# Vision tower with integer attention: probabilities from one bit operation, bf16 differences, moved routing constants, fillers on TensorE

## The edit

The differences of the scores from their row's largest go to a bf16 tile of their own, and the clamp, the quotient and the remainder read that tile. The rounded ratio is no longer clamped from above, and it is scaled by a constant 2^112 times larger, so that what must be masked overflows. The exponent's bits are then taken and inverted, and the operation that masked and wrote bf16 is gone: the probabilities are read as the upper halves of the 32-bit words, and the factor 2^111 comes in with the copies of the turned probabilities. The sign of the row sums is no longer turned, and the factor 0.5 on the scale goes. Five constants of the routing are computed behind the last copy of probabilities. TensorE gets 36 fillers ahead of the ninth group of values, 12 ahead of the first turn of probabilities and 12 ahead of the first products.

```diff
--- before.py
+++ after.py
@@ -19,7 +19,8 @@
 QEPS = 1.1920928955078125e-07
 LN_EPS = 1e-5
 INV_255 = float(np.float32(1.0) / np.float32(255.0))
-FOUR_THIRDS = float(np.float32(4.0) / np.float32(3.0))
+P_LOW = 111
+FOUR_THIRDS = float(np.float32(4.0) / np.float32(3.0)) * 2.0 ** (P_LOW + 1)
 EXP_MASK = 0x7F800000
 
 
@@ -124,7 +125,8 @@
         assert SW * 3 <= RC and SW <= B * M // 2 * 40 // 64
         soft, soft_i = ([part(area_c if i < 3 else area_a, SW * (i % 3), [L, N], dt) for i in range(4)]
                         for dt in (F32, I32))
-        probs = part(area_a, RA, [NG * 2, M], BF16)
+        xi = part(area_a, RA, [L, N], BF16)
+        probs = part(area_a, 0, [NG * 2, M, 2], BF16)
         probs_t = part(area_a, RA + SW // 2, [NG * 2, R], BF16)
         o_q = part(area_c, 0, [2, T], BF16)
         o_v = part(area_a, 0, [2, T])
@@ -288,7 +290,8 @@
 
             blocks, bank = PT[n]
             return copy(probs_t[0:M, blocks[0]:blocks[-1] + 1, :],
-                        bank_b(bank)[0:M, 0:len(blocks) * 128].rearrange("p (a r) -> p a r", r=128)[:, :, 0:R])
+                        bank_b(bank)[0:M, 0:len(blocks) * 128].rearrange("p (a r) -> p a r", r=128)[:, :, 0:R],
+                        2.0 ** P_LOW)
 
         K_HEADS, V_HEADS = 4, (3, 4)
 
@@ -432,10 +435,10 @@
         def _(pe):
             pe.wait_ge(consts, CONSTS)
 
-            def warm(n):
+            def warm(n, bank=WARM_BANK):
 
                 for _ in range(n):
-                    pe.matmul(ps[:, WARM_BANK, 0:128], ones_b[:, :], ones_b[:, :], start=True, stop=True)
+                    pe.matmul(ps[:, bank, 0:128], ones_b[:, :], ones_b[:, :], start=True, stop=True)
 
             warm(36)
             def turn_weights(k):
@@ -592,6 +595,8 @@
             for g in range(2):
                 pe.wait_ge(v_exp_t_ready_a, g + 1)
                 for b0 in range(0, B, VB):
+                    if n == 8:
+                        warm(36, 0)
                     if n >= 3:
                         pe.wait_ge(v_exp_ready, n - 2)
                     for b in range(b0, min(b0 + VB, B)):
@@ -606,7 +611,7 @@
                 blocks, bank = PT[n]
                 for i in blocks:
                     mm = pe.transpose(bank_b(bank)[0:M, (i - blocks[0]) * 128:(i - blocks[0]) * 128 + R],
-                                      probs[0:R, i, :], identb[0:R, 0:R])
+                                      probs[0:R, i, :, 1], identb[0:R, 0:R])
                 mm.then_inc(pt_psum, 1)
 
 
@@ -617,10 +622,12 @@
                                    start=True, stop=True)
                 return mm
 
+            warm(12, 0)
             pe.wait_ge(v_exp_ready, NV)
             pe.wait_ge(p_ready, 1)
             turn_probs(0)
             turn_probs(1)
+            warm(12, 0)
             pe.wait_ge(pt_ready_a, 2)
             attend(0, 0, B // 2).then_inc(av_psum, 1)
             pe.wait_ge(p_ready, 2)
@@ -1028,9 +1035,8 @@
             v.wait_ge(attn_scaled, 1)
             then(v.tensor_scalar(row_max[0:R], row_max[0:R], q_a[2][0:R], None, ALU.min))
             LH = L // 2
-            V_, XI, _, W_ = soft
+            V_, E_, Y0, W_ = soft
             VI, _, QQ, WI = soft_i
-            _, E_, Y0, _ = soft
 
             def half(ap, i):
                 return ap[0:R, i * LH:(i + 1) * LH, :]
@@ -1041,18 +1047,18 @@
             for i in range(2):
 
                 v.wait_ge(attn_scaled, i + 2)
-                then(v.scalar_tensor_tensor(out=half(V_, i), in0=half(V_, i), scalar=q_a[2][0:R], in1=bc(row_max, i),
+                then(v.scalar_tensor_tensor(out=half(xi, i), in0=half(V_, i), scalar=q_a[2][0:R], in1=bc(row_max, i),
                                             op0=ALU.min, op1=ALU.subtract))
-                v.tensor_scalar(half(XI, i), half(V_, i), x0_30[0:R], None, ALU.max).then_inc(xi_ready, 1)
+                v.tensor_scalar(half(xi, i), half(xi, i), x0_30[0:R], None, ALU.max).then_inc(xi_ready, 1)
             for i in range(2):
                 v.wait_ge(q_ready, i + 1)
 
-                then(v.scalar_tensor_tensor(out=half(XI, i), in0=half(QQ, i), scalar=x0_pos[0:R], in1=half(XI, i),
+                then(v.scalar_tensor_tensor(out=half(xi, i), in0=half(QQ, i), scalar=x0_pos[0:R], in1=half(xi, i),
                                             op0=ALU.mult, op1=ALU.add))
                 if i == 0:
 
                     v.wait_ge(v_psum, 40 // VB)
-                then(v.scalar_tensor_tensor(out=half(W_, i), in0=half(XI, i), scalar=pol[0:R, 1:2], in1=half(XI, i),
+                then(v.scalar_tensor_tensor(out=half(W_, i), in0=half(xi, i), scalar=pol[0:R, 1:2], in1=half(xi, i),
                                             op0=ALU.add, op1=ALU.mult))
                 v.wait_ge(power_ready, i + 1)
                 v.scalar_tensor_tensor(out=half(E_, i), in0=half(W_, i), scalar=pol[0:R, 2:3], in1=half(V_, i),
@@ -1061,16 +1067,6 @@
             for i in range(2):
                 n = mark(v.tensor_reduce(row_sum[0:R, i * LH:(i + 1) * LH], half(E_, i), AX.X, ALU.add))
             v.wait_ge(vec, n)
-            then(v.tensor_scalar(row_sum[0:R], row_sum[0:R], -1.0, None, ALU.mult))
-
-            mark(v.tensor_tensor(before[:, :, :], e_idx[:, 0, :].unsqueeze(1).to_broadcast([128, E, E]),
-                                 e_idx[:, 0, :].unsqueeze(2).to_broadcast([128, E, E]), ALU.is_lt))
-
-            hi, mid, lo = (ws_part[:, :, :, q] for q in range(3))
-            then(v.tensor_copy(hi, ws_sb[:, :, :]))
-            then(v.tensor_tensor(ws_rest[:, :, :], ws_sb[:, :, :], hi, ALU.subtract))
-            then(v.tensor_copy(mid, ws_rest[:, :, :]))
-            mark(v.tensor_tensor(lo, ws_rest[:, :, :], mid, ALU.subtract))
             for G0, G1 in P_PARTS:
 
                 l = slice(2 * HG * G0, 2 * HG * G1)
@@ -1080,14 +1076,10 @@
                 then(v.scalar_tensor_tensor(out=w, in0=w, scalar=2.0, in1=y0, op0=ALU.subtract, op1=ALU.mult))
                 then(v.tensor_tensor(w, w, row_sum[0:R, l].unsqueeze(2).to_broadcast([R, l.stop - l.start, N]), ALU.mult))
 
-                then(v.tensor_scalar(w, w, 1048576.0, MAGIC, ALU.min, ALU.add))
-                then(v.tensor_scalar(w, w, MAGIC, FOUR_THIRDS, ALU.subtract, ALU.mult))
-
-                then(v.tensor_scalar(wi, wi, EXP_MASK, EXP_MASK, ALU.bitwise_and, ALU.bitwise_xor))
-                v.scalar_tensor_tensor(out=probs[0:R, 2 * G0:2 * G1].rearrange("p a (h m) -> p (a h) m", m=N),
-                                       in0=w, scalar=2.0 ** -14, in1=w, op0=ALU.is_ge, op1=ALU.mult).then_inc(p_ready, 1)
-
-            mark(v.tensor_scalar(a_mul, q_y[0], 0.5, None, ALU.mult))
+                then(v.tensor_scalar(w, w, MAGIC, MAGIC, ALU.add, ALU.subtract))
+                then(v.tensor_scalar(w, w, FOUR_THIRDS, None, ALU.mult))
+                v.tensor_scalar(wi, wi, EXP_MASK, EXP_MASK, ALU.bitwise_and, ALU.bitwise_xor).then_inc(p_ready, 1)
+
             then(v.memset(stat[:, :, :], 0.0))
 
             def attended(g, t):
@@ -1097,12 +1089,20 @@
 
             attended(0, 0)
             v.wait_ge(pt_psum, 4)
-            probs_out(v.tensor_copy, 3).then_inc(pt_ready_v, 1)
+            probs_out(lambda out, in_, scale: v.tensor_scalar(out, in_, scale, None, ALU.mult), 3).then_inc(pt_ready_v, 1)
+            mark(v.tensor_tensor(before[:, :, :], e_idx[:, 0, :].unsqueeze(1).to_broadcast([128, E, E]),
+                                 e_idx[:, 0, :].unsqueeze(2).to_broadcast([128, E, E]), ALU.is_lt))
+
+            hi, mid, lo = (ws_part[:, :, :, q] for q in range(3))
+            then(v.tensor_copy(hi, ws_sb[:, :, :]))
+            then(v.tensor_tensor(ws_rest[:, :, :], ws_sb[:, :, :], hi, ALU.subtract))
+            then(v.tensor_copy(mid, ws_rest[:, :, :]))
+            mark(v.tensor_tensor(lo, ws_rest[:, :, :], mid, ALU.subtract))
             attended(1, 0)
             attended(0, 1)
             attended(1, 1)
             over_all(8, 3)
-            scales(q_o, a_mul)
+            scales(q_o, q_y[0])
             upper(q_o, 3)
             v.tensor_scalar(proj_scale[h96], w_scale[h96, 6:8], q_o[0][h96], None, ALU.mult).then_inc(proj_scale_ready, 1)
             then(v.memset(qi_t[h96, :, T:NT * 128], 0.0))
@@ -1433,9 +1433,8 @@
                          bank_b(5 + n % 3)[0:M, 0:m * HALF].rearrange("p (b c) -> p b c", c=HALF)).then_inc(v_exp_ready, 1)
 
             LH = L // 2
-            V_, XI, _, _ = soft
+            V_, E_, Y0, _ = soft
             VI, _, QQ, _ = soft_i
-            _, E_, Y0, _ = soft
             sv = ps[0:R, 0:5, 0:4 * M].rearrange("p b (l m) -> p b l m", m=N)
 
             v3 = V_[0:R].rearrange("p (b l) m -> p b l m", b=5)
@@ -1452,7 +1451,7 @@
             v_out(1)
             for i in range(2):
                 act.wait_ge(xi_ready, i + 1)
-                act.activation(QQ[0:R, i * LH:(i + 1) * LH], XI[0:R, i * LH:(i + 1) * LH], ACT.Identity,
```

(43 more changed lines are left out.)

## The computation

```python
def int_log_softmax(x, scale):
    x_int = x / scale
    x_int = x_int - x_int.max(axis=-1, keepdims=True)
    x0, n = (-0.6931, 30)
    x0_int = jnp.floor(x0 / scale)
    x_int = jnp.maximum(x_int, n * x0_int)
    q = jnp.floor(x_int / x0_int)
    r = x_int - x0_int * q
    ...
    z = r * (r + b_int) + c_int
    exp_int = jnp.clip(jnp.floor(z * jnp.exp2(n - q)), 0.0, None)
    exp_sum = exp_int.sum(axis=-1, keepdims=True)
    sm = jnp.round(exp_sum / exp_int)
    big = jnp.floor(jnp.log2(sm))
    big = jnp.where(sm - jnp.exp2(big) >= jnp.exp2(big - 1.0), big + 1.0, big)
    mask = big >= float(2 ** BITS_S)                 # BITS_S = 4
    qlog = jnp.clip(big, 0.0, float(2 ** BITS_S - 1))
    return jnp.where(mask, 0.0, jnp.exp2(-qlog))
...
attn, s_attn = fq_act(attn)
attn = int_log_softmax(attn, s_attn)
o = jnp.einsum('bhnm,bhmd->bhnd', attn, v)
o = o.transpose(0, 2, 1, 3).reshape(B, N, C)
o, _ = fq_act(o)
```

## Baseline

| what | value |
| --- | --- |
| time, median of 3 (lowest to highest) | 262.32 us (262.0 to 263.14) |
| the profiled execution: time, span | 262.76 us, 261.0 us |
| TensorE busy, weight loads busy | 195.2 us, 176.3 us |
| VectorE busy, ScalarE busy | 168.3 us, 115.0 us |
| mean granted clock of TensorE | 0.785 |
| granted clock by 40ths of the span, 78 to 157 us | 0.5 throughout |
| the 28 fillers ahead of the scatter (line 438) | 162.22 to 165.37 us |
| transposes of the values between 115 and 121 us (line 598) | 54, from 115.17 to 120.08 us |

### Its profile

How to read it: one execution, slowest core, us unless ns; L and a number is a source line. 1 busy time by engine, 2 the same in 40 slices (tenths; PEclk the granted TensorE clock), 3 DMA queues, 4 the chain that set the end, 5 groups by cost and what they waited for, 6 DMA issues and landing times.

```text
span 261.0 us, 4399 instructions
## 1 busy us (share of the span) xinstructions
PE 195.2 (75%) x1523; PEld 176.3 (68%) x1524; DVE 168.3 (64%) x439; ACT 115.0 (44%) x158; POOL 43.3 (17%) x64
## 2 busy tenths in 40 slices
PE   3899776969969944237963232988799999999990
PEld 3799753645668944236961132987799999999990
DVE  0286856796879989999967998942344444344221
ACT  1459082774588799997106420005221322222210
POOL 8301021000000000000000003581113213113112
PEclk9999975986965555555555555799999999999997
DMA  6979999920000000000007400024300000000000
GB/s 251 328 203 217 209 222 301 328 87 0 3 0 1 3 0 0 0 3 0 3 0 233 135 0 3 32 77 121 122 3 18 21 15 6 1 15 15 30 5 0
DMA packets 15519, 19.64 MB, mean 75 GB/s; under 512 B 1319, under 2 KB 13288, under 8 KB 15248
## 3 DMA queue, kind: packets, MB, share of 16 engines
q1 hardware_dynamic: 12944, 17.00, 23.8%
q0 software_dynamic: 1184, 1.69, 2.0%
q10 hardware_dynamic: 1376, 0.75, 1.1%
HBM read 16.14 MB, written 4.03 MB: 77 GB/s over the span
## 4 chain that ended last, share of the span: by engine, by line
PE 51%; DVE 19%; ACT 15%; DMA 5%; issue 5%; POOL 3%; DVEq 0%; POOLq 0%; ACTq 0%
PE ps L707 14%; PE ps L718 11%; PE ps L534 7%; PE ps L481 5%; PE ps L615 4%; ACT area_d L1432 4%; DMA area_a<-in_x_dram 3%; POOL slots L412 2%; PE ps L582 2%; ACT area_c L1352 2%; PE ps L469 2%; DVE area_c L298 2%; ACT area_c L1356 2%; DVE small L885 2%; DVE area_a L957 2%
## 5 line engine op out<-in xcount | busy, mean ns | idle before, releaser
L707 PE MATMUL ps<-area_a 96*128 96x128 f32 (+1 forms) x384 | 45.7, 274 | 1.2 <-issue 0.7
L707 PEld LDWEIGHTS ps<-area_a 96*128 96x128 f32 (+1 forms) x384 | 44.2, 191 | 1.7 <-issue 1.0
L718 PE MATMUL ps<-w_sb,area_a 128*128 x192 | 33.7, 326 | 0.0
L718 PEld LDWEIGHTS ps<-w_sb,area_a 128*128 128x128 f32 x192 | 30.9, 190 | 0.0
L534 PE MATMUL ps<-area_c,w_t 96*96 96x512 bf16 (+1 forms) x108 | 23.6, 388 | 6.7 <-DVE area_c L879 6.7
L1520 ACT ACTIVATE area_a<-ps 128x768 f32<-128x768 f32 x16 | 13.0, 810 | 35.3 <-PE ps L707 35.3
L422 POOL DMA_INDIRECT out_dram<-area_a x16 | 17.7, 1104 | 62.2 <-DVE area_a L1246 62.2
L1241 DVE TENSOR_TENSOR area_a<-ps,area_c 128x192 f32<-128x192 f32 x16 | 5.7, 357 | 29.5 <-PE ps L718 29.5
L598 PE MATMUL ps<-identb,area_a 96*102 96x96 bf16 x128 | 12.4, 288 | 15.9 <-ACT area_d L1432 13.7
L534 PEld LDWEIGHTS ps<-area_c,w_t 96*96 96x96 bf16 x108 | 12.6, 146 | 17.1 <-DVE area_c L879 7.5
L598 PEld LDWEIGHTS ps<-identb,area_a 96*102 96x102 bf16 x128 | 11.5, 204 | 16.8 <-ACT area_d L1432 14.0
(11 more groups left out here) (233 smaller groups left out, 359.6 us busy)
## 6 DMA issues: line engine op xcount, KB each, us to landing
w_sb<-in_L_ffn_W_dram SPq DMA_DIRECT2D x2, 2304.0 KB
w_sb<-in_L_ffn_W_dram SPq DMA_DIRECT2D x6, 768.0 KB, 11.7
area_a<-in_x_dram SPq DMA_DIRECT2D x2, 1536.0 KB, 10.2
slots<-area_c SPq DMA_DIRECT2D x1, 1568.0 KB, 8.1
area_a<-slots SPq DMA_DIRECT2D x1, 1176.0 KB, 8.3
area_c<-in_L_ffn_b_dram SPq DMA_DIRECT2D x1, 768.0 KB, 8.9
area_d<-in_L_tok_W_dram ACTq DMA_DIRECT2D x1, 576.0 KB, 10.4
area_d<-in_L_attn_w_qkv_dram SPq DMA_DIRECT2D x1, 432.0 KB, 9.6
```

The source lines that it names most:

```text
L707: mm = pe.matmul(ps[:, 2 * k + f // 3, (f % 3) * 128:(f % 3 + 1) * 128], w1_tile[k][0:p, c, f * 128:(f + 1) * 128], xg_t[k][0:p, c, :], st ...
L718: mm = pe.matmul(ps[:, 4 + k, 0:C], h_t[k][:, f, :], w2_sb[:, bass.ds(e, 1), f, :], start=f == 0, stop=f == FC - 1)
```

## Expected

Between 98 and 137 us three engines were taken to set the end in turn, with TensorE setting it in the attention products. The terms -0.35 - 3.6 + 1.1 = -2.85 us gave 259.5 us, range 257.9 to 263.3.

## On the chip

Faster: a run takes 1.1% less time than it did.

The changed kernel took 260.02 us in the median of 4 executions (259.73 to 264.21), the kernel before 262.73 us; the ratio is 0.9894 with a 95% interval of 0.9856 to 0.9932. The profiled execution has a span of 258.2 us, before it was 261.0 us, and a mean granted clock of 0.817, before 0.785. A median counts all executions, while a ratio and its interval leave out the slow ones, those over 1.5% above their kernel's fastest; of the profiled executions only that of the kernel before with the fillers alone is a slow one.

A forecast was written before the change was run, and what follows sets the result against it.

The forecast's parts named there:

- The products at the higher clock: TensorE's 128 attention products: if 60 fillers release the clock for most, 54 ns each in place of 82, 3.6 us gained.
- The removed masking operation: Last VectorE operation of each probabilities part, 1.22 us in the first, ahead of waits other engines set: counted as nothing.
- The moved routing constants: Five routing operations of about 0.22 us each move into the products' reductions, where VectorE comes to be the bound: +1.1 us.
- The bf16 differences: Clamp of the score differences on VectorE, 0.75 us, about half gone on bf16; ScalarE starts its chain 0.35 us earlier.
- The way to the other side: Clock falls back before the products, the last 12 fillers delay them about 0.3 us, moved operations cost 1.1 us: 263.4 us.

## Looking back

### Why the forecast of 259.5 us came out near, and its terms did not

**The main cause.** The changed kernel measured 260.02 us against 262.73, and the cause of what is the change's own is TensorE's clock: with the fillers it rises from 0.50 to 1.00 for the first products of attention. The changed work is timed from one join to another, that is, between two GpSimd operations over the partitions: the join of the scores' extremes ahead of it and the join of the products' extremes behind it. With the 60 fillers taken out, this stretch grew from 42.48 to 43.78 us, and the first 32 products took 2.73 us in place of 1.77. The 43.51 us of the kernel before show that the rest of the change gains nothing there by itself. In two profiles the changed kernel gains 1.03 and 1.90 us in this stretch. The remaining 1.77 us between the two profiles of the first comparison are not shown to be the change's: 1.14 us came ahead of it and 0.63 us behind it, in code that is the same. A second profile of the changed kernel reached the first join at 93.73 us and not at 92.37, while the two of the kernel before reached it at 93.51 and 94.04, and a second profile of the kernel before took 123.34 us behind the second join, as the changed kernel did (123.35). In 12 further executions it took 260.98 us against 262.47 of the kernel before, ratio 0.9955 (0.9922 to 0.9988).

**The products at the higher clock: the mechanism right, the size wrong.** The forecast put 54 ns for a product in place of 82, without saying where the 54 came from, and, supposing the clock up for most of the 128, a gain of 3.6 us. A product did take 50 to 55 ns (32 in 1.61 to 1.77 us). The share was the mis-sized step: the clock rose at about 112.5 us, nine microseconds ahead of the products, and fell at about 122.8 us, when 1.3 us of products, some 24 of them at 53 ns, were done. In the other profile it fell 2.3 us into them. The changed kernel's first 32 products ran at 1.00 in part and the next 64 took 5.26 us, as before the change. By the stretch with and without fillers the term is 1.30 us, or 2.16 us by the changed kernel's second profile. "The fillers release the clock" and "the clock is up for the work that needs it" are two steps; the forecast took the second from the first, under an "if".

**The edges move.** In two profiles of the changed kernel the clock rose at about 112.5 and 114.9 us and fell at 122.8 and 125.1; counted from the first join, it rose 20.2 and 21.2 us behind it and fell 30.4 and 31.4 us behind it. The Trainium skill, page "TensorE: Matmul & The Clock Gate", section "What's actually happening", says that the point at which the clock rises differs from run to run of one kernel. These two profiles agree.

**The removed masking operation: not nothing.** The forecast gave no gain for the VectorE operation that masked the probabilities and wrote them as bf16 (1.22 us in the first of three parts), since ScalarE and TensorE set the time there. While the clock is at 0.50 the runs agree: without the fillers the rest of the change, this removal included, gained nothing, though that rest also holds the moved routing operations, which cost 0.54 us. With fillers alone added to the kernel before, TensorE finished its first 32 products early and then waited 0.71 us for just that operation in the second part, and the stretch shrank by 0.41 us only. In the changed kernel, without the operation, that turn of probabilities starts without a wait. The fillers and the rest of the change need each other, -0.41 us and +0.27 us alone and -1.03 us together, and adding up their effects one by one missed it. That it is this operation and no other part of the rest is read from the wait; no run put it back alone.

**The moved routing constants: right in sign, half in size.** The forecast charged 1.1 us. With the five operations put back at their old place, the stretch is 0.54 us shorter, 41.94 in place of 42.48 us. In the changed kernel they overlap one another and take 0.85 us (129.84 to 130.69), and 0.28 us of that was a wait for the last products anyway. At the old place they stand in the 1.48 us in which VectorE of the changed kernel waits for ScalarE.

**The bf16 differences: 0.22 us in place of 0.35.** The clamp went from 0.75 to 0.49 us, and the last nine copies of the turned values on ScalarE begin 20.44 us behind the join where they began 20.66 us behind it. The Trainium skill, page "VectorE: DVE Perf Modes", section "The perf-mode tier table", gives an operation of one tensor and a scalar 693 ns on bf16 and 1227 ns on fp32 at 2048 elements. The clamp agrees in direction, 0.49 and 0.75 us at 1020 elements, and is further from a halving.

**The sum.** Forecast -0.35 - 3.6 + 1.1 = -2.85 us. The runs give -0.22 for the clamp, -1.30 for the fillers, with the rest of the change in place, and +0.54 for the routing, together -0.98, against 1.03 us measured from join to join in the first profile. The forecast of 259.5 us lies near the first 260.02 because a term nearly three times too large met an early first join and an early landing of rows. That is luck: the forecast had no term for either, and in 12 further executions the medians differ by 1.49 us and not by 2.85.

**The way to the other side.** The forecast named a clock that falls back before the products as the way to 263.4 us, a time just outside its own range, which ended at 263.3. The clock stayed up through four microseconds of transposes (113.80 to 118.01 us) and fell into the products instead. With 8 fillers for the 36 it was at 0.50 until the products began, and rose just then; that kernel had the shortest stretch, 41.33 us. So in that profile a late rise gained as well, and the delay of 0.25 us by the two groups of 12 fillers ahead of the products was paid back.

**What stays open.** One execution of the changed kernel took 264.21 us at a mean clock of 0.796, where the three others stood at 0.817 to 0.819. The fillers may have failed to raise the clock in it; it has no profile, so that is not shown. The kernel with 8 fillers for the 36 ran four times, at 258.83 to 259.7 us, below all 12 executions of the changed kernel on that chip; most of that difference lay ahead of the first join in the two profiles, and more executions were not tried. Whether the fillers favour the early first join is open too: the 72 products ahead of the scores took 11.28 us in four of five profiles with new fillers and 12.9 to 13.0 us in the three without.

### What to carry to other kernels

A filler is worth what runs while the clock is up, so place it by the time at which the clock falls again, and read both edges in the windows of more than one profile. A move of small operations into "later" time costs as soon as the engine there becomes the bound; the waits of the faster kernel decide, not those of the one before. And a gain of 1% is judged on a stretch between two fixed events and on many executions: here the first comparison showed nearly three times what its own profile shows for the stretch that was changed.

### What the runs showed of the hardware

- TensorE can be busy without a gap and stay at 0.50: the windows of the changed kernel show 1.00 of 1.00 us busy with products of 17 columns between 124 and 125 us, at a granted clock of 0.50.
- The clock stayed at 1.00 from 113 to 122 us with TensorE busy for as little as 0.27 us of one microsecond (119 to 120 us), and fell at about 122.8 us while TensorE was fully busy with products of 17 columns.
- In the profile with 8 fillers for the 36 the clock rose at about 122.3 us, behind two groups of 12 products of 128 x 128 with ten transposes between them, and fell at about 125.7 us, while products of 17 columns ran without a gap.
- The same code ahead of the change ended between 92.30 and 94.04 us in eight profiles of six kernels; in the three profiles that were compared, the difference arises in 72 products that took 11.28 or 12.9 us, as the clock rose earlier or later among them.
